# Causal mask of an attention kernel: from a TensorE product to VectorE's row minimum

## The diff under test

The queries' weights are scaled by -1/8 instead of 1/8, so PSUM holds negated scores. The mask has the opposite sign, +1e9, and lies in one bf16 tile `masks` of 1024 columns whose last 128 are the diagonal tile; a unit of width `w` uses its last `w` columns. TensorE's mask products go. VectorE's reduction becomes one `tensor_tensor_reduce`, which adds the mask over the unit's whole width, writes the masked negated scores back to PSUM and accumulates the row's minimum, which is the negated maximum. The exponential reads the scores with scale -1. For the last layer ScalarE copies that layer's 512-column mask into `masks` once. `own_T` and `ident_b` move into space shared with other tiles.

```diff
--- before.py
+++ after.py
@@ -174,10 +174,10 @@
                 stand(k, "side", ev)
                 if kind == "qk":
                     lags[ev] = lag
-    return slots, lags
-
-
-SLOTS, LAGS = make_schedule()
+    return slots, lags, first
+
+
+SLOTS, LAGS, FIRST = make_schedule()
 NS = len(SLOTS)
 
 
@@ -335,9 +335,11 @@
         sin_t = sb("sin_t", [P, SEQ])
         cos_own = sb("cos_own", [P, OWN])
         sin_own = sb("sin_own", [P, OWN])
-        own_T = sb("own_T", [P, OWN])
         select = sb("select", [P, CT, P])
         mask_b = sb("mask_b", [P, CW], BF16)
+
+
+        masks = sb("masks", [P, SEQ], BF16)
 
         mask_parts = [part[:, :, :].rearrange("p t d -> p (t d)") for part in (x_own, x1_own)]
 
@@ -357,8 +359,6 @@
         own_hi, own_lo = own_place[:, 0:OWN], own_place[:, OWN:2 * OWN]
 
         ident = sb("ident", [P, P])
-        ident_b = sb("ident_b", [P, P], BF16)
-        causal_b = sb("causal_b", [P, P], BF16)
         iota8 = sb("iota8", [P, NE])
         neg_half = sb("neg_half", [P, NT])
 
@@ -407,6 +407,8 @@
         prob_t = cut(2, 2, 2, NT, P)
         v_all = cut(NT, NKV * HD)
         o_t = cut(2, 2, CW)
+
+        own_T = o_t[:, 0, 0, 0:OWN]
         q_sb = cut(2, CW)
         ra = cut(2, CW)
         rb = cut(2, CW)
@@ -432,6 +434,7 @@
         scan_w = cut(2 * DM + 2 * SH + 4 * TAPS + 4 + 2 + 20 + SH + NV)
         tri = cut(2, P)
         ones = cut(P)
+        ident_b = cut(P // 2).bitcast(BF16)
         order_b = cut(P).bitcast(BF16).rearrange("p (d t) -> p d t", d=2)
 
         dtr = cut(NV, SH)
@@ -575,6 +578,7 @@
         s_glo = sem("s_glo")
         s_own = sem("s_own")
         s_mask = sem("s_mask")
+        s_masks = sem("s_masks")
 
         s_swap = [sem("s_swap0"), sem("s_swap1")]
         s_rc = sem("s_rc")
@@ -777,7 +781,7 @@
             fill(c_pad[:, :, :], 0.0)
             fill(ident[:, :], 0.0)
             fill(ident_b[:, :], 0.0)
-            fill(causal_b[:, :], 0.0)
+            fill(masks[:, :], 0.0)
             fill(tri[:, :, :], 1.0)
             fill(order_b[:, :, :], 0.0)
             fill(ones[:, :], 1.0)
@@ -799,7 +803,7 @@
                 pool.tensor_tensor(diag[j], ident[:, :].unsqueeze(1).to_broadcast([P, TAPS, P]),
                                    cw[:, j, :].unsqueeze(2).to_broadcast([P, TAPS, P]), ALU.mult).then_inc(s_diag, 1)
 
-            keep(causal_b[:, :], [[-1, P]], 0, 1, -1e9)
+            keep(masks[:, SEQ - P:SEQ], [[-1, P]], 0, 1, 1e9)
             pool.iota(iota8[:, :], pattern=[[1, NE]], base=0, channel_multiplier=0,
                       allow_small_or_imprecise_dtypes=True).then_inc(s_const, 1)
 
@@ -1063,7 +1067,7 @@
                     act.wait_ge(s_dn, first_gu(l) // 2)
                 if l > 0 and n == first_unit(l) + 3:
                     act.wait_ge(s_ya, first_gu(l) // 2)
-                act.activation(prob[:, n % R_PROB, 0:w], scores_of(n, 0, w), ACT.Exp,
+                act.activation(prob[:, n % R_PROB, 0:w], scores_of(n, 0, w), ACT.Exp, scale=-1.0,
                                bias=negmax[:, n % R_ROW:n % R_ROW + 1],
                                accum_out=rowsum[:, n % R_ROW:n % R_ROW + 1]).then_inc(s_e, 1)
 
@@ -1110,7 +1114,7 @@
                     act.wait_ge(s_side, SIDE[done[-1]] + 1)
                 act.activation(wqk_hi[:, i % 2, 0:QW], wqkv[:, i % 2, 0:QW], ACT.Copy)
 
-                act.activation(wqk_hi[:, i % 2, QW:], wqkv[:, i % 2, QW:], ACT.Copy, scale=HD ** -0.5).then_inc(s_qhi, 1)
+                act.activation(wqk_hi[:, i % 2, QW:], wqkv[:, i % 2, QW:], ACT.Copy, scale=-HD ** -0.5).then_inc(s_qhi, 1)
 
             def expert_high(j):
 
@@ -1122,9 +1126,13 @@
 
             act.wait_ge(s_own, 80)
             for n, part in enumerate(mask_parts):
-                ins = act.activation(mask_b[:, n * OWN:(n + 1) * OWN], part, ACT.Copy)
+                ins = act.activation(mask_b[:, n * OWN:(n + 1) * OWN], part, ACT.Copy, scale=-1.0)
             ins.then_inc(s_mask, 1)
             for k in range(NS):
+                if k == FIRST[LAST] - 30:
+
+                    act.wait_ge(s_m, first_unit(LAST))
+                    act.activation(masks[:, SEQ - CW:SEQ], mask_b[:, :], ACT.Copy).then_inc(s_masks, 1)
                 if side_at(k - 1):
                     side_out(side_at(k - 1))
                 if SLOTS[k]["gu_split"] is not None:
@@ -1451,9 +1459,16 @@
 
             def maximum(n):
 
+                _, l, g, qt, p, hh, nk = UNITS[n]
+                w = nk * P
+
                 dve.wait_ge(s_s, n + 1)
-                dve.tensor_reduce(negmax[:, n % R_ROW:n % R_ROW + 1], scores_of(n, 0, UNITS[n][6] * P), AX.X, ALU.max,
-                                  negate=True).then_inc(s_m, 1)
+                if l == LAST:
+                    dve.wait_ge(s_masks, 1)
+                mask = masks[:, SEQ - w:SEQ]
+                dve.tensor_tensor_reduce(out=scores_of(n, 0, w), in0=scores_of(n, 0, w), in1=mask, scale=1.0,
+                                         scalar=3e38, op0=ALU.add, op1=ALU.min,
+                                         accum_out=negmax[:, n % R_ROW:n % R_ROW + 1]).then_inc(s_m, 1)
 
             def row_recips(j):
 
@@ -1555,7 +1570,7 @@
                 dve.wait_ge(s_qhi, i + 1)
                 dve.tensor_tensor(wqk_lo[:, i % 2, 0:QW], wqkv[:, i % 2, 0:QW], wqk_hi[:, i % 2, 0:QW].bitcast(F32),
                                   ALU.subtract)
-                dve.scalar_tensor_tensor(out=wqk_lo[:, i % 2, QW:], in0=wqkv[:, i % 2, QW:], scalar=HD ** -0.5,
+                dve.scalar_tensor_tensor(out=wqk_lo[:, i % 2, QW:], in0=wqkv[:, i % 2, QW:], scalar=-HD ** -0.5,
                                          in1=wqk_hi[:, i % 2, QW:].bitcast(F32), op0=ALU.mult, op1=ALU.subtract)\
                     .then_inc(s_qlo, 1)
 
@@ -1565,6 +1580,8 @@
                 dve.tensor_tensor(wg_lo[:, j % 2, :], w_stage[:, j % R_STAGE, :], wg_hi[:, j % 2, :].bitcast(F32),
                                   ALU.subtract).then_inc(s_glo, 1)
 
+
+            dve.wait_ge(s_const, 8)
             for k in range(NS):
                 u = main_at(k - LAG_O, "unit")
                 if u and UNIT[u] % 4 == 3:
@@ -1853,21 +1870,12 @@
                     pe.wait_ge(s_e, before + 1)
                 if l > 0 and before < first_unit(l):
                     pe.wait_ge(s_a, first_gu(l) - (SCORES[n][0] < 2 and nk <= CT))
-                if l == LAST:
-
-                    pe.wait_ge(s_mask, 1)
                 q = qs[:, query_slot(l, g, c), 2 * p + hh, qt % CT * P:(qt % CT + 1) * P]
                 for k0 in range(0, nk, CT):
                     w = max(min(nk - k0, CT), 2) * P
                     dst = scores_of(n, k0 * P, k0 * P + w)
                     pe.matmul(dst, q, k_hi[:, g, k0 * P:k0 * P + w], start=True, stop=False)
-                    last = k0 + CT >= nk
-                    ins = pe.matmul(dst, q, k_lo[:, g, k0 * P:k0 * P + w], start=False, stop=not last)
-                    if last:
-                        cols, mask = ((k0 * P, k0 * P + w), mask_b)
-                        if l < LAST:
-                            cols, mask = (qt * P, (qt + 1) * P), causal_b
-                        ins = pe.matmul(scores_of(n, *cols), ident_b[:, :], mask[:, :], start=False, stop=True)
+                    ins = pe.matmul(dst, q, k_lo[:, g, k0 * P:k0 * P + w], start=False, stop=True)
                 ins.then_inc(s_s, 1)
 
             def transposes(n):
```

## What the kernel has to compute

```python
def _attention(x, wq, wk, wv, wo, cos, sin, causal_bias):
    ...
    q = q * c + _rot_half(q) * sn
    k = k * c + _rot_half(k) * sn
    ...
    scores = jnp.einsum('bhqd,bhkd->bhqk', q, k) / jnp.sqrt(jnp.asarray(HD, x.dtype))
    scores = scores + causal_bias          # 0 where key <= query, else -1e9
    attn = jax.nn.softmax(scores, axis=-1)
    out = jnp.einsum('bhqk,bhkd->bhqd', attn, v)
    out = out.transpose(0, 2, 1, 3).reshape(b, s, NH * HD)
    return out @ wo

x = hidden_states
for l in range(L):                         # 4 layers
    res = x
    h = _rms(x, ln1_w[l])
    h = _attention(h, wq[l], wk[l], wv[l], wo[l], cos, sin, causal_bias)
    x = jnp.clip(res + h, -100.0, 100.0)
    res = x
    h = _rms(x, ln2_w[l])
    h = _moe(h, wr[l], wg[l], wu[l], wd[l])
    x = jnp.clip(res + h, -100.0, 100.0)
```

## The kernel as it stood

| | |
|---|---|
| time, median of 3 runs | 1391.94 us (1382.05 to 1394.22) |
| span of the profiled execution, slowest core (4) | 1377.4 us |
| spans of the 8 cores | 1366.5 to 1377.4 us |
| mean granted TensorE clock, core 4 | 0.959 |
| TensorE (PE) busy | 1277.1 us, 93% |
| TensorE weight loads (PEld) busy | 989.3 us, 72% |
| ScalarE (ACT) busy | 986.2 us, 72% |
| VectorE (DVE) busy | 935.3 us, 68% |
| GpSimd (POOL) busy | 123.6 us, 9% |
| chain that ended last | PE 63%, issue 15%, DVE 11%, ACT 7%, DMA 2% |

### Its profile

How to read it: one execution, slowest core, us unless ns; L and a number is a source line. 1 busy time by engine, 2 the same in 40 slices (tenths; PEclk the granted TensorE clock), 3 DMA queues, 4 the chain that set the end, 5 groups by cost and what they waited for, 6 DMA issues and landing times.

```text
span 1377.4 us, 25791 instructions; the slowest of 8 cores (1366.5 to 1377.4 us)
## 1 busy us (share of the span) xinstructions
PE 1277.1 (93%) x8579; PEld 989.3 (72%) x8579; DVE 935.3 (68%) x1929; ACT 986.2 (72%) x2452; POOL 123.6 (9%) x136
## 2 busy tenths in 40 slices
PE   8995999999999989999999999899999999978987
PEld 3773676677778877677777787677777778866666
DVE  6586787876644698897675367888876644657844
ACT  3543788878775778898787566888878775657854
POOL 2241000000001220000000032100000002220001
PEclk8785799999999999999999999999999999989997
DMA  4002121101001231110010113221101001121100
GB/s 127 1 1 89 45 57 45 30 20 30 13 18 43 61 102 43 48 45 20 18 29 8 28 54 89 64 56 43 26 20 24 24 13 43 55 69 39 44 13 27
DMA packets 36225, 55.88 MB, mean 41 GB/s; under 512 B 7808, under 2 KB 17024, under 8 KB 35584
## 3 DMA queue, kind: packets, MB, share of 16 engines
q1 hardware_dynamic: 36096, 54.23, 14.5%
HBM read 32.05 MB, written 0.13 MB: 23 GB/s over the span
## 4 chain that ended last, share of the span: by engine, by line
PE 63%; issue 15%; DVE 11%; ACT 7%; DMA 2%; SPq 1%; POOL 1%; ACTq 0%; DVEq 0%; POOLq 0%
PE ps_o L1909 13%; PE ps_t L1886 11%; PE ps_s L1863 7%; PE ps_s L1865 6%; PE ps_t L1944 5%; PE ps_s L1769 3%; PE ps_s L1771 3%; PE ps_s L1770 3%; PE ps_o L1827 2%; ACT arena L1066 2%; DMA arena<-arena 2%; DVE negmax L1455 2%; PE ps_s L1870 1%; DVE qs L1448 1%; PE ps_t L1647 1%
## 5 line engine op out<-in xcount | busy, mean ns | idle before, releaser
L1455 DVE TENSOR_REDUCE negmax<-ps_s 128x1 f32<-128x1024 f32 (+7 forms) x416 | 315.5, 769 | 113.0 <-PE ps_s L1870 111.1
L1043 ACT ACTIVATE arena<-ps_t 128x512 f32<-128x512 f32 (+3 forms) x624 | 294.9, 517 | 119.1 <-PE ps_t L1886 118.8
L1066 ACT ACTIVATE arena<-ps_s,negmax 128x1024 f32<-128x1024 f32 (+7 forms) x416 | 322.5, 775 | 33.7 <-DVE negmax L1455 30.9
L1886 PE MATMUL ps_t<-ident,arena 128*128 128x128 f32 x1920 | 282.8, 276 | 6.0 <-ACT arena L1094 3.2
L1863 PE MATMUL ps_s<-k_hi,qs 128*128 128x512 f32 (+2 forms) x624 | 254.2, 407 | 18.2 <-ACT arena L1066 11.7
L1909 PE MATMUL ps_o<-arena 128*64 128x256 f32 x1920 | 231.1, 386 | 3.1 <-issue 3.1
L1886 PEld LDWEIGHTS ps_t<-ident,arena 128*128 128x128 f32 x1920 | 210.6, 141 | 30.4 <-issue 23.7
L1865 PE MATMUL ps_s<-k_lo,qs 128*128 128x512 f32 (+2 forms) x624 | 215.7, 353 | 0.0
L1909 PEld LDWEIGHTS ps_o<-arena 128*64 128x64 f32 x1920 | 131.6, 137 | 73.5 <-issue 18.8
L1863 PEld LDWEIGHTS ps_s<-k_hi,qs 128*128 128x128 f32 x624 | 120.5, 193 | 59.5 <-issue 42.0
L1491 DVE TENSOR_TENSOR arena<-arena,ps_s 128x512 f32<-128x512 f32 (+1 forms) x112 | 72.4, 648 | 95.8 <-ACT arena L1080 95.1
(11 more groups left out here) (219 smaller groups left out, 1853.4 us busy)
## 6 DMA issues: line engine op xcount, KB each, us to landing
arena<-arena SPq DMA_DIRECT2D x328, 64.0 KB, 2.0
arena<-w_gate_up SPq DMA_DIRECT2D x56, 256.0 KB, 2.6
wqkv<-w_attn SPq DMA_DIRECT2D x28, 192.0 KB, 2.4
arena<-w_down SPq DMA_DIRECT2D x4, 1024.0 KB, 5.2
wo<-w_o SPq DMA_DIRECT2D x28, 128.0 KB, 2.0
wlay<-w_layer SPq DMA_DIRECT2D x4, 133.0 KB, 5.8
hT<-u_feat SPq DMA_DIRECT2D x2, 256.0 KB, 4.7
x<-u_tok SPq DMA_DIRECT2D x1, 512.0 KB, 6.1
```

Of the source, the lines that this page charges most:

```text
L1043: act.activation(prob_t[:, quad, p, hh, k0:k1, :], ps_t[:, ch % 2, 0:(k1 - k0) * P].rearrange("p (k n) -> p k n", n=P), ACT.Copy).then_inc ...
L1066: act.activation(prob[:, n % R_PROB, 0:w], scores_of(n, 0, w), ACT.Exp, bias=negmax[:, n % R_ROW:n % R_ROW + 1], accum_out=rowsum[:, n % R ...
L1455: dve.tensor_reduce(negmax[:, n % R_ROW:n % R_ROW + 1], scores_of(n, 0, UNITS[n][6] * P), AX.X, ALU.max, negate=True).then_inc(s_m, 1)
L1886: ins = pe.transpose(ps_t[:, ch % 2, k % CT * P:(k % CT + 1) * P], prob[:, n % R_PROB, k * P:(k + 1) * P], ident[:, :])
```

## A guess before measuring

The prediction took TensorE to bound the kernel where the change acts; 33 us saved, less about 14 us lost, gave 1391.9 - 19 = 1373 us, range 1348 to 1400.

## Timing with the edit

The kernel now needs 1.2% less time.

The kernel before took 1386.99 us and the changed kernel 1370.39 us (medians of 10 runs each, timed side by side): ratio 0.9882, 95% interval 0.9841 to 0.9923, or 16.6 us less. The medians are of all ten; the ratio leaves out the executions in which one die ran over 1% longer at a lower clock.

What follows compares the result with a forecast made beforehand.

Steps and rivals of the forecast that it cites:

- TensorE bounds the kernel, so taking work from it pays: Where the change acts, TensorE was taken as the bound, busy for 93% of the span.
- At most 33 us come off TensorE: Removed mask products on TensorE: 384 of 0.07 us make 27 us, 32 wide ones of 0.2 us make 6 us.
- Busy time of the mask groups overstates them: TensorE's mask products: busy figures of 89.0 and 13.0 us were said to overstate them, because matmuls overlap.
- The fused pass costs about the same as the plain reduction: VectorE on 128 columns: 288 ns for the same kind of instruction from SBUF, against 283 ns for the plain reduction.
- The allowance of up to 60 ns for writing to PSUM: VectorE writing scores back to PSUM: 0 to 60 ns each allowed, up to 25 us more.
- The accumulator read adds 35 us of VectorE work: VectorE's fused operation brings an accumulator read: 416 x 83 ns is 35 us more work.
- the read's delay of a row about cancels the product's: Latency from scores to exponential: the mask product's 0.07 us leaves it, about cancelling the added accumulator read.
- About 14 us are lost again, through VectorE and ScalarE: Of the 33 us saved on TensorE, about 14 us were counted lost, with about half lost to queueing in wide stretches.
- Narrow stretches get nearly all of it; wide ones, where VectorE and ScalarE are over 85% busy, half: Nearly all of TensorE's saving should reach the end in narrow stretches; about half is lost to queueing in wide ones.
- The strongest way to the slower side, a pass that is 200 ns longer because it writes to PSUM: VectorE gains over 100 us and bounds wide stretches, time about 1415 us; slower by over 1% had 0.20.

## Review

### Why the prediction was right, and which of its steps were not

The forecast was 1373 us, 19 us faster than before; the kernel ran at 1370.4 us, 16.6 us faster (ratio 0.9882, 0.9841 to 0.9923). The main cause is TensorE without its mask products: with VectorE's plain minimum in both kernels, taking the products away cut the median span of the cores at a mean clock of 0.97 or more from 1366.9 to 1350.8 us, 16.1 us; with the fused pass in both, from 1370.2 to 1355.3 us, 14.9 us. VectorE's costlier pass gives 3.3 to 4.5 us of it back. The rest of the change (negated scores, the longer mask tile, tiles moved into shared space) measured 1366.9 us against 1366.5 us of the kernel before, and 0.9995 by the times. By these spans the whole change is worth 11.2 us, from 1366.5 to 1355.3 us.

Point by point:

- *TensorE bounds the kernel, so taking work from it pays.* Right. Taking the products away made the kernel faster, and a second product per unit, on a kernel with one product and the plain minimum, made that kernel 14.3 us slower by span.
- *At most 33 us come off TensorE.* The mechanism was right, the term too large. It was read from one place, where a product stood ahead of a transpose and took 0.07 us. Over all units the time from the last score product to the next matmul fell by 23.5 us: 0.061 us a unit in the wide stages, but 0.036 us in the narrow ones, where in about half of the units the next unit's scores follow, which started 0.04 us behind the product. The 512-column products of the last layer took 0.15 us each, not 0.2.
- *Busy time of the mask groups overstates them.* Right as far as it goes (89.0 and 13.0 us against 23.5 us on the spot). The fall of TensorE's busy time, 32.6 us, still overstates what the end got, twofold. The Trainium skill, Perfetto Trace Analysis, Identifying the Most-Contended Engine, warns that the share of matmul busy time is not a good measure of how close a kernel is to its limit, because pipelined instructions look smaller in the trace. This trace agrees that busy time misleads, but here the rows look larger than their cost: 232 ns for a product that took 0.04 to 0.07 us of the stream.
- *The fused pass costs about the same as the plain reduction.* Right: 302 against 283 ns on 128 columns, 1232 against 1224 ns on 1024. The allowance of up to 60 ns for writing to PSUM was needed for 7 to 24 ns. The Trainium skill, VectorE: DVE Perf Modes, The perf-mode tier table, has `tensor_reduce` and `tensor_tensor` with an operand in PSUM both at 1x, one result a cycle, and the near equal durations of the plain reduction and the fused pass agree.
- *The accumulator read adds 35 us of VectorE work.* Too large. It lasts 142 ns, longer than the 83 ns that were taken from another instruction, but starts before the pass has ended and ends 0.058 us after it; VectorE's busy time rose by 20.2 us, of which the passes themselves take 5.1 us and the reads about 15. That the read's delay of a row about cancels the product's, which is gone, holds: 0.058 us against 0.04 to 0.07 us.
- *About 14 us are lost again, through VectorE and ScalarE.* Losses of about this size are there (7 to 9 us and 3.3 to 4.5 us), but against a saving of 23.5 us and not 33, and VectorE's part is small. How the 14 us come about isn't shown: half of the saving that the 0.07 and 0.2 us give the wide stages (13 us) and the last layer (6 us) is 10 us. VectorE's pass took 3.3 to 4.5 us. The other loss came with TensorE's own saving: of 23.5 us on the spot 14.9 to 16.1 us reached the end, while TensorE's waits for exponentials grew by 5.7 us and those for VectorE's emptied bank by 6.6 us. Making ScalarE 34 us lighter, by leaving out the row sum, changed this by 1 to 2 us.
- *Narrow stretches get nearly all of it; wide ones, where VectorE and ScalarE are over 85% busy, half.* This step failed, and it came out the other way round. A narrow stage is the first 64 units of a layer, of up to 4 key tiles, a wide one the units of 5 to 8 behind them. The three narrow stages took 287.5 us before and 286.9 us after; the wide ones 511.6 and 505.7 us, the last layer's attention 84.9 and 82.2 us. The figures of over 85% were read from 540 to 620 us, which was taken for wide but is narrow up to 598.7 us. Taken apart, the narrow stage of layer 1 has VectorE busy for 78.5 of 94.3 us (83%) and ScalarE for 83.1 (88%); the wide stage behind it has 115.3 (68%) and 133.7 (78%) of 170.3 us, with TensorE at 98%. With the plain minimum in both kernels the products' going gave 3.3 us in the narrow stages, of 6.9 us on the spot, and 8.4 of 11.7 us in the wide ones. So the rule that about half is lost where the other engines are that full fits the narrow stages, to which the figures belong; the wide ones kept 72%, more than half but not nearly all. The fused pass then took 3.1 us in the narrow stages, all that was gained there, and 1.7 us in the wide ones; each unit has the read's 0.058 us whatever its width. That fullness is the cause is argued, not shown; the one run that bears on it, a ScalarE 34 us lighter, raised the products' worth in the narrow stages from 3.3 to 5.7 us.
- *The strongest way to the slower side, a pass that is 200 ns longer because it writes to PSUM.* It didn't happen; the pass is 7 to 24 ns longer (702 against 685 ns and 574 against 550 ns at 512 and 384 columns).

So the mechanism of the forecast was right and its closeness was luck, in two ways. Two terms were too large and partly cancelled: 33 us for TensorE where 15 to 16 us reached the end, and 14 us of loss where the pass cost 3.3 to 4.5 us. And the 19 us are near the 16.6 us of the times, whose interval is wide (10.7 to 22 us), more than near the 11.2 us that the cores at 0.97 or more show; the 5 us between these two no run explains. What also stays open is which dependency makes TensorE stand for the missing 7 to 9 us: the waits that grew are named, but no run removed one.

### What to carry to other kernels

Cost a small matmul that is to go by the start-to-start gaps around it, in every kind of place where it stands, and not by its busy time or by one place; here 102 us of busy time were 23.5 us of gap and 15 to 16 us at the end. When work moves from the bounding engine to another, compare the two in each stage, and find where a stage begins and ends from its instructions before you read its figures: the stretch that was taken for wide here was narrow for 58.7 of its 80 us. In the narrow stages, with VectorE 83% and ScalarE 88% busy, a pass whose result came some 0.08 us later per unit was enough to cancel the gain. To split a change with a gain and a cost, run the square of both parts; it showed here that a nearly right total had hidden two wrong terms. And compare the spans of cores at one clock beside the times: they agree within 0.4 us where two kernels should be alike, and showed 11.2 us where the times gave 16.6.

### What the runs showed of the hardware

- A fused add and minimum over f32 scores in PSUM, with a bf16 mask from SBUF and the result written back to the same place, took 1232 ns for 1024 columns, against 1224 ns for the plain reduction.
- Its accumulator read lasts 142 ns in the profile and ends 58 ns after the pass. The one behind ScalarE's exponential lasts 224 ns, and taking 416 of them away (93 us) cut ScalarE's busy time by 34 us.
- A bf16 mask product of 128 columns took 0.06 to 0.07 us of TensorE's stream ahead of a transpose, and 0.04 us ahead of the next unit's scores, though its row says 232 ns.
